# A Mamba tower on one core: dt summed on TensorE and copied by ScalarE, with a new order in a unit

## What was changed

The two sums that end softplus leave GpSimd. TensorE adds `l_ - e_ + v_` in PSUM with three matmuls, against the identity and a new matrix `minus`, and ScalarE copies the sum to `dt`. GpSimd keeps only `dt * x`, which moves from between its first and second product with C to behind the third. The 16 gathers of the second sequence, 8, 4 and 4 in unit 0, are issued as 6 before unit 0, 6 in it ahead of `dt_times_x(1)`, and 4 after its first product. In a unit ScalarE does the whole of softplus after decay 0, the copy of `dt` after decay 8 and its burst of SiLUs after decay 14; VectorE's error term comes after scan 0 instead of 6, and several small steps of norms and experts are moved. TensorE's list is reordered, and its zero matmuls in a unit go from 2 + 1 + 2 + 1 at four folds to 1 + 1 at two.

```diff
-            def softplus(u):
-
-                pool.wait_ge(sem("sp_l"), u + 1)
-                pool.wait_ge(sem("sp_c"), u + 1)
-                pool.tensor_tensor(l_[:], l_[:], e_[:], ALU.subtract).then_inc(sem("sp_log1p"), 1)
-                pool.wait_ge(sem("sp_log1p"), u + 1)
-                wait(pool, "dt_in_dram", 16 * u)
-                pool.tensor_tensor(dt[:], v_[:], l_[:], ALU.add).then_inc(sem("dt_ready"), 1)
+            def dt_times_x(u):
...
+            for t in range(TB, TB + 6):
+                gather(t)
...
-                    for t in range(TB, TB + 8):
+                    for t in range(TB + 6, TB + 12):
                         gather(t)
-                    softplus(1)
+                    dt_times_x(1)
                 if 2 in on_pool(u):
                     input_product(u, 2)
                 by_c(u, 0)
                 if u == 0:
-                    for t in range(TB + 8, TB + 12):
+                    for t in range(TB + 12, TILES):
                         gather(t)
-                if 2 < u + 2 < UNITS:
-                    softplus(u + 2)
                 by_c(u, 1)
                 if u + 1 < UNITS:
                     input_product(u + 1, 0)
                 by_c(u, 2)
-                if u == 0:
-                    for t in range(TB + 12, TILES):
-                        gather(t)
-                    softplus(2)
+                if u + 2 < UNITS:
+                    dt_times_x(u + 2)
...
             def conv(u, bank):
                 pe.wait_ge(sem("act_ready"), CB * batch(u) + (CB if way(u) else chunk(u) + 1))
                 if bank == PRE:
-                    pe.wait_ge(sem("sp_l"), u)
-                    pe.wait_ge(sem("sp_c"), u)
+                    pe.wait_ge(sem("dt_ready"), u)
...
             def pre(u):
                 pe.wait_ge(sem("x_ready"), u + 1)
-                wait(pe, "sp_l", u)
-                wait(pe, "sp_c", u)
+                wait(pe, "dt_ready", u)
                 pe.wait_ge(sem("dtproj_ready"), min(u, 1) + 1)
                 pe.matmul(ps[:, PRE, :], dtproj[:, way(u), :], x_of(u), start=True, stop=True) \
                   .then_inc(sem("pre_ps"), 1)
+
+            def sum_dt(u):
+
+                pe.wait_ge(sem("sp_c"), u + 1)
+                pe.matmul(ps[:, PRE, :], ident[:], l_[:], start=True, stop=False)
+                pe.matmul(ps[:, PRE, :], minus[:], e_[:], start=False, stop=False)
+                pe.matmul(ps[:, PRE, :], ident[:], v_[:], start=False, stop=True).then_inc(sem("dt_ps"), 1)
...
+            sum_dt(1)
...
+            sum_dt(2)
             for u in range(1, UNITS):
                 second, third = u - 1 in ENDS, u - 2 in ENDS
                 if u + 2 < UNITS:
@@ -860,76 +858,76 @@
                     turn_normed(u - 2)
                 if is_unit(u):
                     b_rows(u, 1)
+                if is_unit(u - 1):
+                    add_nought(1)
+                    sum_states(u - 1, 2)
                 if third:
                     hidden(ENDS[u - 2], 1)
                 if u - 2 in QUICK:
                     logits(u - 2)
+                if u + 2 < UNITS:
+                    bc(u + 2)
+                if u + 2 < UNITS:
+                    sum_dt(u + 2)
                 if is_unit(u - 1):
-                    add_nought(2)
-                    sum_states(u - 1, 2)
+                    sum_states(u - 1, 3)
...
-                if is_unit(u - 1):
-                    partial(u - 1)
+                    add_nought(1)
+                    sum_states(u, 0)
...
                 if is_unit(u):
-                    add_nought(1)
                     sum_states(u, 1)
...
+            def dt_out(u):
+                sc.wait_ge(sem("dt_ps"), u)
+                wait(sc, "dt_in_dram", 16 * u)
+                sc.activation(dt[:], ps[:, PRE, :], ACT.Copy).then_inc(sem("dt_ready"), 1)
...
                     if u != 1 and u + 2 < UNITS:
                         softplus_exp(u + 2)
-                if p == 2:
-                    if u - 2 in ENDS:
-                        hidden_relu(ENDS[u - 2], 1)
-                if p == 3:
-                    if norm_b(u) is not None:
-                        rsqrt(norm_b(u))
                     if u == 1:
+                        dt_out(2)
                         softplus_in(u + 2)
                         softplus_exp(u + 2)
                     if u + 2 < UNITS:
                         softplus_plus1(u + 2)
-                    if u - 2 in ENDS:
-                        hidden_relu(ENDS[u - 2], 2)
-                    if u - 2 in QUICK:
-                        choice_mask(u - 2)
-                    if u - 2 in QUICK:
-                        choice_rows(u - 2)
-                if p == 4:
                     if u + 2 < UNITS:
                         softplus_ln(u + 2)
+                if p == 2:
                     if u + 2 < UNITS:
                         bc_out(u + 2)
...
                 if p == 8:
+                    if u + 2 < UNITS:
+                        dt_out(u + 2)
...
+                    burst(u)
...
+            ch.mark(dve.tensor_scalar(minus[:], ident[:], -1.0, None, ALU.mult))
...
+                    if u + 2 < UNITS:
+                        log1p_error(u + 2)
```

More of the change, by code:

```diff
@@ L152, in build @@
         ident = sb("ident", [P, P])
+        minus = sb("minus", [P, P])
         fold = sb("fold", [P, 32])
@@ L760, in free_bank @@
                     if k == 0 and u == QUICK[0]:
-                        pe.wait_ge(sem("sp_l"), UNITS)
-                        pe.wait_ge(sem("sp_c"), UNITS)
+                        pe.wait_ge(sem("dt_ready"), UNITS)
                     elif k == 0:
@@ L866, in _ @@
                     logits(u - 2)
+                if u + 2 < UNITS:
+                    bc(u + 2)
+                if u + 2 < UNITS:
+                    sum_dt(u + 2)
                 if is_unit(u - 1):
-                    add_nought(2)
-                    sum_states(u - 1, 2)
+                    sum_states(u - 1, 3)
+                if second:
+                    turn_normed(ENDS[u - 1])
+                if third:
+                    hidden(ENDS[u - 2], 2)
+                if 2 <= u <= CB + 1:
+                    turn_chunk(CB + u - 2)
+                if is_unit(u - 1):
+                    way_out(u - 1)
+                if second:
+                    logits(ENDS[u - 1])
                 if u - 2 in QUICK:
                     turn_choice(u - 2)
[L872 to L875, removed]
+                if is_unit(u) and 2 in on_dve(u):
+                    b_rows(u, 2)
+                if is_unit(u):
+                    skip_product(u)
                 if is_unit(u - 1):
-                    add_nought(1)
-                    sum_states(u - 1, 3)
+                    partial(u - 1)
                 if third:
@@ L881, in _ @@
                 if 2 <= u <= CB + 1:
-                    turn_chunk(CB + u - 2)
+                    x_chunk(CB + u - 2, LONG)
                 if u - 2 in QUICK:
                     hidden(u - 2, 0)
-                if second:
-                    turn_normed(ENDS[u - 1])
-                if is_unit(u - 1):
-                    way_out(u - 1)
                 if is_unit(u):
[L890 to L893, removed]
-                    partial(u - 1)
+                    add_nought(1)
+                    sum_states(u, 0)
                 if u - 2 in QUICK:
                     hidden(u - 2, 1)
[L897 to L901, removed]
                 if is_unit(u):
                     b_rows(u, 3)
-                if third:
-                    experts_out(ENDS[u - 2])
-                if u - 2 in QUICK:
-                    hidden(u - 2, 2)
-                if 2 <= u <= CB + 1:
-                    x_chunk(CB + u - 2, LONG)
                 if second:
                     turn_choice(ENDS[u - 1])
-                if u - 2 in QUICK:
-                    hidden(u - 2, 3)
                 if u + 3 < UNITS:
                     conv(u + 3, PRE)
[L916 to L919, removed]
                 for v in zeds(u):
@@ L925, in _ @@
                         gate_chunk(2, LONG)
+                if third:
+                    experts_out(ENDS[u - 2])
+                if u - 2 in QUICK:
+                    hidden(u - 2, 2)
                 if 2 <= u <= CB + 1:
@@ L928, in _ @@
                 if is_unit(u):
-                    add_nought(1)
                     sum_states(u, 1)
                 if u - 2 in QUICK:
+                    hidden(u - 2, 3)
+                if u - 2 in QUICK:
+                    experts_out(u - 2)
+                if u - 2 in QUICK:
                     turn_back(u - 2)
+                if third:
+                    turn_back(ENDS[u - 2])
                 if second:
@@ L1147, in between @@
                         softplus_plus1(u + 2)
-                    if u - 2 in ENDS:
-                        hidden_relu(ENDS[u - 2], 2)
-                    if u - 2 in QUICK:
-                        choice_mask(u - 2)
```

(74 more changed lines are left out.)

## What the kernel has to compute

```python
h = table[:, 192:256][ids]                    # 2 x 2048 tokens, 64 numbers each
h = h + attn(layernorm(h))
h = h + ffn(layernorm(h))                     # argmax over 32 experts, one expert per token

def mamba(u, ...):                            # in attn: once forward, once on the reversed sequence
    x, z = split(u @ in_w.T)                  # 128 channels each
    x = silu(dwconv_causal(x, conv_w, conv_b))
    x_dbl = x @ xproj_w.T
    dt = softplus(x_dbl[..., :R] @ dt_w.T + dt_b)
    Bm, Cm = x_dbl[..., R:R + N], x_dbl[..., R + N:]       # N = 16 states
    # per token: h = h * exp(dt * A) + (dt * x) * Bm ;  y = sum over states of h * Cm
    y = selective_scan(x, dt, Bm, Cm, -exp(A_log), D)
    return y * silu(z) @ out_w.T
```

## Where the time went without the edit

| what | before |
|---|---|
| median of 3 runs | 605.67 us (600.47 to 607.28) |
| the profiled execution | 605.67 us, span 603.9 us |
| GpSimd busy | 510.7 us (85%) |
| VectorE busy | 489.1 us (81%) |
| TensorE busy | 487.5 us (81%) |
| ScalarE busy | 359.2 us (59%) |

### Its profile

How to read it: one execution, slowest core, us unless ns; L and a number is a source line. 1 busy time by engine, 2 the same in 40 slices (tenths; PEclk the granted TensorE clock), 3 DMA queues, 4 the chain that set the end, 5 groups by cost and what they waited for, 6 DMA issues and landing times.

```text
span 603.9 us, 5803 instructions
## 1 busy us (share of the span) xinstructions
PE 487.5 (81%) x1691; PEld 180.0 (30%) x1691; DVE 489.1 (81%) x606; ACT 359.2 (59%) x636; POOL 510.7 (85%) x186
## 2 busy tenths in 40 slices
PE   2987864797887878788998888878887885888797
PEld 1422321223232232323232323232333222333243
DVE  3568973869497798979899989988998899799941
ACT  1488744565674657574957485838574864354533
POOL 5606999989789699989999999999999999989600
PEclk9998985989688898978999999999999999789999
DMA  6647898783646337374643874387428841900000
GB/s 59 21 126 145 195 154 170 176 174 90 135 110 164 87 99 152 103 157 122 139 110 101 188 178 110 107 193 164 110 83 175 207 111 43 206 4 10 10 0 17
DMA packets 51010, 71.06 MB, mean 118 GB/s; under 512 B 16499, under 2 KB 17443, under 8 KB 50979
## 3 DMA queue, kind: packets, MB, share of 16 engines
q1 hardware_dynamic: 47986, 69.36, 49.4%
q0 software_dynamic: 1024, 1.05, 3.6%
q10 hardware_dynamic: 1968, 0.29, 0.3%
HBM read 60.19 MB, written 10.49 MB: 117 GB/s over the span
## 4 chain that ended last, share of the span: by engine, by line
POOL 26%; DVE 25%; PE 19%; issue 17%; ACT 7%; SPq 3%; DMA 2%; POOLq 0%; DVEq 0%; ACTq 0%
DVE st L1483 17%; POOL st L493 12%; POOL st L484 9%; DVE st L1468 3%; PE ps L693 3%; PE ps L705 3%; POOL x L458 2%; PE ps L611 2%; ACT ps L1067 2%; PE ps L809 2%; POOL l_ L470 1%; POOL dt L473 1%; PE ps L793 1%; PE ps L646 1%; PE ps L638 1%
## 5 line engine op out<-in xcount | busy, mean ns | idle before, releaser
L493 POOL TENSOR_TENSOR st<-st,repC 128x2048 f32<-128x2048 f32 x63 | 285.1, 4531 | 12.1 <-ACT carry L1073 10.4
L1483 DVE TENSOR_TENSOR_SCAN st<-ps,carry,st 128x512 f32<-128x512 f32 x192 | 234.8, 1266 | 21.5 <-ACT ps L1067 10.4
L1067 ACT ACTIVATE ps<-dtS,negA 128x512 f32<-128x512 f32 x256 | 169.6, 680 | 50.0 <-DVE st L1483 48.9
L484 POOL TENSOR_TENSOR st<-duS,repB 128x2048 f32<-128x2048 f32 x30 | 135.8, 4527 | 8.0 <-PE ps L705 8.0
L693 PE MATMUL ps<-Bw,nought 128*128 128x512 f32 x194 | 105.2, 655 | 0.0
L705 PE MATMUL ps<-st,fold 128*32 128x512 f32 x504 | 72.0, 645 | 37.2 <-POOL st L493 37.2
L1483 DVE TENSOR_TENSOR_SCAN st<-ps,zero,st 128x512 f32<-128x512 f32 x64 | 78.7, 1268 | 6.8 <-ACT ps L1067 5.6
L1468 DVE TENSOR_TENSOR st<-duS,ps 128x2048 f32<-128x2048 f32 x33 | 74.8, 2267 | 9.4 <-PE ps L680 6.9
L624 PE MATMUL ps<-act,wT 128*128 128x512 f32 x128 | 58.1, 596 | 0.3 <-ACT act L1016 0.3
L458 POOL DMA_INDIRECT x<-in_L_tok_ple_table,idx x32 | 30.6, 957 | 31.3 <-DMA dtS<-dt_dram 19.4
L1073 ACT ACTIVATE carry<-st 128x4 f32<-128x4 f32 x48 | 9.8, 203 | 74.9 <-DVE st L1483 74.4
(11 more groups left out here) (134 smaller groups left out, 606.4 us busy)
## 6 DMA issues: line engine op xcount, KB each, us to landing
repC<-bc_dram SPq DMA_DIRECT2D x64, 256.0 KB, 5.9
duS<-du_dram SPq DMA_DIRECT2D x60, 256.0 KB, 4.3
dtS<-dt_dram SPq DMA_DIRECT2D x60, 256.0 KB, 7.6
repB<-bc_dram SPq DMA_DIRECT2D x60, 128.0 KB, 2.9
dt_dram<-dt SPq DMA_DIRECT2D x16, 256.0 KB, 2.2
du_dram<-du SPq DMA_DIRECT2D x16, 256.0 KB, 2.0
bc_dram<-bc_sb SPq DMA_DIRECT2D x16, 64.0 KB, 5.3
dtS<-dt_dram SPq DMA_DIRECT2D x8, 128.0 KB, 3.1
```

The lines of the kernel that those rows point to most:

```text
L484: pool.tensor_tensor(st[:, r], duS[:, u % 2], row, ALU.mult).then_inc(sem("dbu_pool"), 1)
L493: pool.tensor_tensor(st[:, r], st[:, r], row, ALU.mult).then_inc(sem("hc_ready"), 1)
L1067: sc.activation(decay_bank(u, r, q), dtS[:, u % 2, q], ACT.Exp, scale=negA[:, way(u), q, r:r + 1]).then_inc(sem("decay_ready"), 1)
L1483: dve.tensor_tensor_scan(st[:, r, q, order], decay_bank(u, r, q)[:, order], st[:, r, q, order], first, ALU.mult, ALU.add).then_inc(sem("sc ...
```

## On the chip

Run time went down by 6.6%.

| what | before | after |
|---|---|---|
| median | 606.14 us (12 runs) | 576.96 us (12 runs, 563.03 to 580.09) |
| ratio, 95% interval | | 0.9342 (0.9299 to 0.9385) |
| the profiled execution | 605.67 us, span 603.9 us | 563.03 us, span 561.2 us |
| GpSimd busy | 510.7 us | 472.6 us |
| VectorE busy | 489.1 us | 489.2 us |

By the ratio the kernel after takes about 566 us, 606.14 times 0.9342.

The account below looks back on a forecast made before the run. GpSimd was taken to bound the later units, a chain of scans, carries, decays and TensorE's results the earlier ones; 14 + 4.5 + 3 less 2.5 us, about 19 us, gave 587 us, range 575 to 600 us.

Parts of the forecast that it names:

- The second half: Seven later units: GpSimd sets the pace at about 31 us; relief of 2.6 us gives about 2 us a unit, 14 us.
- The first half: Six units paced by a chain of scans, carries, decays and TensorE's results: about 0.7 us a unit, 4 to 5 us.
- The start: Unit 0: fewer gathers and sums ahead of the first products give some 3 us.
- The early error term: Each unit after scan 0: it waits for all of softplus, ScalarE making no decay; a few tenths of a us a unit.
- The end: The tail behind the last scan: hardly changes.
- The three added matmuls: TensorE in each unit: off the path, while four zero matmuls of 0.66 us each go.
- The way to the other side: VectorE waits 0.45 us a unit more, 6 us over 14 units, lower first-half clock: about 612 us; slower had 0.06.

## Review

### Why the prediction was wrong, and what was right in it

The forecast was 587 us, between 575 and 600; the change takes the kernel to about 566 us, 0.9342 of 606.14. It got the direction right and less than half of the size.

**The main cause.** VectorE's work stayed at 489 us and the span fell by 42.7 us, so what went away is idle time of VectorE: 9.4 us of it in unit 1, 18.8 us in units 2 to 6, 13.8 us in units 7 to 13. Two parts of the change took it away. One is GpSimd's relief of two sums of 1.28 us a unit. The other is the new order of the steps on all engines, in which ScalarE's burst of SiLUs comes one decay earlier and dt is made early. In units 7 to 13 neither part did anything alone: from 212.2 us, the moved sums alone made 213.7, the new order alone 214.4, and both 198.6. In units 2 to 6 each gave something, 12.5 and 8.9 us, and both 18.6. Over the whole kernel the moved sums took 2.4% off (ratio 0.9759), the new order with the sums left on GpSimd 2.2% (0.978), and both 6.6%.

**The second half: the right size, for half of the reason.** The prediction said that GpSimd was full in the later units, that 2.6 us a unit would leave it, and that some 2 us of them would be gained, 14 us in seven units. Measured: 212.2 to 198.6 us, 13.6 us. The floor was named right too: 28.4 us a unit, with GpSimd idle for 0.3 us of 198.6. But this relief, which was its whole reason, gave nothing by itself: with the sums moved and the order as it was, GpSimd was idle for 16.3 us in these units and VectorE still for 20.7, for ScalarE at the turn of a unit (up to 3.4 us each time) and for TensorE's fold. With the new order alone GpSimd was full, 212.7 of 214.4 us. The two limits had the same height, so either part alone gave nothing, and that the number came out right is in part luck. VectorE's busy time, 27.6 us of a 30.3 us unit, had been read as what it needed; whether its 2.8 us of idle time were themselves on a path, and not just slack behind GpSimd, was not asked.

**The first half: the step that failed.** For the first units the prediction gave 4 to 5 us: GpSimd's relief returned in part, 0.7 us a unit, on a chain of scans, carries, decays and TensorE's results that was taken to stay. Measured: 28.1 us over units 1 to 6 (216.1 to 188.0 us), six times as much. The chain had been seen but not priced, and the change rewrites exactly it. At one turn of a unit before, ScalarE made no decay for 9.1 us, VectorE had 3.6 us of scans in hand, and idled for 2.38 and 3.07 us. After, the burst begins one decay earlier, beside a product of 2.28 us, and VectorE idled there for 0.29 and 1.02 us. Moving only the burst, in the old order, gave 7.7 us in units 2 to 6. Moving it back in the new order cost 21 us there and 9 to 13 us in the later units. The share for GpSimd's relief was too small as well: the sums moved alone gave 12.5 us in units 2 to 6, some of it perhaps through the granted clock, which was 1.00 there and 0.89 before. There is one measure of what the clock is worth: with four more zero matmuls a unit in the kernel after it rose from 0.92 to 1.00 in these units, and they took 2.6 us less.

**The start: wrong sign, and the saving one unit later.** Some 3 us were given for fewer gathers and sums in unit 0. The kernel came to unit 1 2.6 us later, at 83.6 in place of 81.0 us; why isn't shown. Unit 1 itself became 9.5 us shorter, which the prediction didn't list by itself. Before, VectorE stood there once for 9.63 us for TensorE's fold, which stood for GpSimd's last product of unit 0, behind four gathers and three small steps of softplus. So gathers and sums did stand ahead of a product on the path, but of the last one. The new order alone makes unit 1 11.2 us shorter and the moved sums alone 6.3 us; the gathers put back in the kernel after changed start, unit 0 and unit 1 together by 1.4 us.

**The early error term: not a cost but a condition.** The prediction took off 2.5 us because VectorE's error term after the first scan would wait for the whole softplus. The kernel after shows no wait of VectorE for it in units 2 to 13. With the term put back behind scan 6 in the kernel after, and TensorE's sum behind it, ScalarE waited 50.8 us for dt in units 7 to 13 and the kernel took 643.3 us, 6% more than before the change. Since dt is now copied by the engine that makes the decays, dt must be ready when that engine comes to it.

**The end: right as far as it went.** The tail behind the last scan was said to stay, and took 32.4 us in both profiles; units 14 and 15, which the prediction didn't list, became 3.5 us shorter.

**TensorE: right for the new order.** The three added matmuls were put off the path, and in units 7 to 13 of the kernel after neither VectorE nor ScalarE shows a wait for them. In the old list they are on one: they stood ahead of the fold that VectorE waited for in the kernel with sums, burst and early dt. The four fewer zero matmuls of a unit brought nothing: with all of them back the kernel took 562.95 us, ratio 0.929 against 0.934.

**The way to the other side did not happen.** It had VectorE waiting 0.45 us more in every unit and a lower clock in the first half. VectorE's idle time fell in every stretch from unit 1 to unit 13, and the granted clock of units 2 to 6 was 0.92, where it was 0.89 before. In units 7 to 13 it did fall, from 1.00 to 0.95, and they became 13.6 us shorter all the same.

**What stays open.** Sums and burst together in the old order took 615 us, and with dt made early 607 us, where VectorE waited 17.7 us in units 7 to 13 for TensorE's last fold, behind the sum, a hidden layer and a zero matmul in the old list. So more of the new order is needed: TensorE's list, the new places of small steps on ScalarE and VectorE, or several of these. Which of them wasn't tried, and the smallest set of moves that gives the whole gain wasn't found. How much of the first half's gain is the granted clock's is known from that one measure alone.

### What to carry to other kernels

When one engine is full and the next has little idle time (here 9%), price that idle time before crediting relief of the first. Follow the second engine's gaps to what ends them; if they come from a third engine they can be a limit of their own, here at the same 212 us. Try to put a long stretch of the engine that feeds the scans beside the consumer's longest other operation, and not beside its last short ones. Before work is moved onto a feeding engine in line, look when its input is ready: the same copy of dt showed no wait with its input early, and with it late the engine waited over 7 us a unit and the unit became 5.8 us longer.

### What the runs showed of the hardware

- **The clock at the tail.** The tail behind the last scan took 32.4 us at a granted clock of 0.98 (the kernel after) and 40.1 us at 0.72 (the same kernel with the gathers back, whose work in the tail is the same). Each line has the stretch, its us, the busy us (x instructions) of TensorE's matmuls, its weight loads, VectorE, ScalarE and GpSimd, then the granted clock, the DMA share and GB/s:

```profile
528.80:561.20 32.40, 26.04 (x120) 12.29 (x120) 10.93 (x27) 9.65 (x19) 1.26 (x1) 0.98 0.05 13
```

```profile
535.70:575.80 40.10, 34.57 (x120) 15.91 (x120) 11.03 (x27) 9.61 (x19) 1.26 (x1) 0.72 0.04 10
```

  The same 120 matmuls took 26.0 and 34.6 us. With the four zero matmuls of a unit back, all four runs had 0.979 over the span and lay within 2.2 us of each other, where 12 runs of the kernel after, at 0.904 to 0.932, ranged over 17 us. So zeros that gain next to nothing in the best run may still buy a steady time; that is what four runs of one kernel suggest. They don't do it by themselves: the kernel before, with all of its zeros, had 0.918 to 0.938.
- **A table load.** ACT_TABLE_LOAD took 1.28 us and the SiLU behind it began 0.02 us later (188.72, 1.28 long, then 190.02). The Trainium skill, ScalarE: Activation LUTs, section What ACT_TABLE_LOAD costs, gives about 1283 ns for the load, which this trace shows, and a drain of about 1380 ns with it, which this trace doesn't show.
- **GpSimd against VectorE.** A product of 128x2048 took 4.53 us on GpSimd and 2.27 us on VectorE. The Trainium skill, GPSIMD Engine Reference, section Elementwise — side-by-side cycle accounting, gives 4497 and 2293 ns for an add of that length, and the trace agrees. The sums of 1.28 us on GpSimd took 0.69 us on VectorE, where the first softplus of unit 0 is made. An estimate from these durations: both sums on VectorE would have been 9.7 us in units 7 to 13, and VectorE had 5.5 us of idle time left there after the change.
